# Attention and experts in one block, with buffers and banks shared

**Profile.** The page is one execution under the profiler, slowest core; times in us unless marked ns, Lnnn a source line. Parts: engine busy times, 40 slices in busy tenths (PEclk is TensorE's granted clock), DMA queues, the critical chain, the costliest instruction groups (busy, mean ns, idle before and its releaser), DMA issues. The chain is left out here.

```text
span 685.3 us, 17032 instructions
## 1 busy us (share of the span) xinstructions
PE 528.3 (77%) x6014; PEld 458.9 (67%) x6014; DVE 442.7 (65%) x1494; ACT 285.6 (42%) x658; POOL 271.7 (40%) x320
## 2 busy tenths in 40 slices
PE   0888989999898697988968888661079999999930
PEld 0777778787677575866857666551079998989820
DVE  2368768877886845778758297654137877777730
ACT  2444335434525434335444252120036766666640
POOL 2123221212113534112363210375304777777773
PEclk9999999999999989999999899855569999999985
DMA  4210001010100101000111000011642222221100
GB/s 132 103 32 18 25 9 33 27 32 9 33 25 25 40 25 48 25 9 25 48 42 32 10 17 17 18 43 40 143 94 65 72 74 80 65 76 51 32 18 0
DMA packets 36801, 29.29 MB, mean 43 GB/s; under 512 B 5948, under 2 KB 34119, under 8 KB 36464
## 3 DMA queue, kind: packets, MB, share of 16 engines
q1 hardware_dynamic: 29616, 18.73, 9.7%
q0 software_dynamic: 4992, 8.54, 3.9%
q10 hardware_dynamic: 2112, 0.95, 0.7%
HBM read 17.70 MB, written 12.31 MB: 44 GB/s over the span
## 5 line engine op out<-in xcount | busy, mean ns | idle before, releaser
L807 POOL TENSOR_TENSOR qk_tok<-rot_a,rot_b 128x512 f32<-128x512 f32 x32 | 40.5, 1267 | 191.8 <-PE ps_vg L556 139.3
L1196 POOL DMA_INDIRECT out_y<-yo,hx x92 | 90.7, 986 | 33.1 <-issue 32.8
L926 DVE TENSOR_TENSOR s<-ps_s,consts 128x512 f32<-128x512 f32 x128 | 83.2, 682 | 0.7 <-PE ps_s L567 0.7
L723 ACT ACTIVATE q_par<-ps_qk,consts 128x256 f32<-128x256 f32 x64 | 26.8, 471 | 133.5 <-PE ps_qk L575 133.5
L292 POOL DMA_INDIRECT scratch<-h,row x64 | 62.9, 983 | 30.6 <-issue 18.3
L1242 DVE SCALAR_TENSOR_TENSOR a_sb<-g_sb,hx,ps_gu 128x128 f32<-128x128 f32 x184 | 55.3, 342 | 29.9 <-ACT g_sb L1167 29.9
L1091 PE MATMUL ps_gu<-wide_hi,hT_hi 128*128 x184 | 60.6, 329 | 1.6 <-DVE hT_lo L1232 1.6
L1112 PE MATMUL ps_y<-down,aT 128*128 x368 | 50.4, 280 | 10.8 <-ACT aT L1172 10.3
L819 POOL TENSOR_TENSOR ln_r<-ln_v,minus_half 128x4 f32<-128x4 f32 x16 | 16.5, 1033 | 102.8 <-DVE ln_v L173 102.8
L575 PE MATMUL ps_qk<-consts,qk_tok 128*128 128x128 f32 x128 | 23.9, 315 | 42.5 <-POOL qk_tok L807 42.5
L943 DVE TENSOR_TENSOR gated<-og,ps_t 128x512 f32<-128x512 f32 x30 | 20.6, 688 | 55.1 <-PE ps_t L621 55.1
(11 more groups left out here) (166 smaller groups left out, 1486.3 us busy)
## 6 DMA issues: line engine op xcount, KB each, us to landing
hx<-scratch SPq DMA_DIRECT2D x92, 66.0 KB, 1.9
xT<-in_xT SPq DMA_DIRECT2D x32, 128.0 KB, 2.7
x_tok<-in_x SPq DMA_DIRECT2D x16, 256.0 KB, 2.8
out_y<-yo,hx POOLq DMA_INDIRECT x92, 2.3
wide<-in_gu SPq DMA_DIRECT2D x1, 1024.0 KB, 5.0
down<-in_dp SPq DMA_DIRECT2D x1, 1024.0 KB, 7.0
scratch<-h,row POOLq DMA_INDIRECT x64, 2.3
scratch<-pad SPq DMA_DIRECT2D x15, 66.0 KB
```

The source lines that it names most:

```text
L807: pool.tensor_tensor(qk_tok[n % 2][:].rearrange("p c d -> p (c d)"), rot_a[:], rot_b[:], ALU.add).then_inc(qktok_done, 1)
L926: dve.tensor_tensor(s32[(n + 1) % 2][g][:].rearrange("p (r i) -> p r i", i=P), ps_s[g][:].rearrange("p (r i) -> p r i", i=P), causal_mask, ...
L1196: pool.indirect_dma_start(args["out"], bass.IndirectOffsetOnAxis(ap=hx[q % HX][:, c, D + 2:D + 3].bitcast(I32), axis=0), yo[q % YO][:, c, ...
```

**Starting point.**

| what | value |
|---|---|
| time, median of 3 runs | 687.19 us (686.94 to 687.22) |
| profiled execution | 687.09 us, span 685.3 us |
| TensorE busy, 30 to 430 us (attention) | 346.87 of 400 us, granted clock 0.96 |
| VectorE / ScalarE / GpSimd busy there | 289.17 / 162.20 / 111.63 us |
| TensorE busy, 470 to 500 us (the seam) | 0.62 of 30 us, granted clock 0.50 |
| TensorE busy, 520 to 660 us (experts) | 128.28 of 140 us, granted clock 1.00 |
| VectorE / ScalarE / GpSimd busy there | 104.69 / 91.10 / 105.37 us |
| GpSimd, power of one group to that of the next | 651.53 to 658.28 us: 6.75 us |

**Task.**

```python
def attention(x):                       # 8 heads, key width 16, value width 32
    q, k, v, g = x @ wq, x @ wk * 16 ** -0.5, x @ wv, x @ wg
    qr, kr = rotate(q), rotate(k)       # by sin and cos of the position
    qk = einsum("bhik,bhjk->bhij", qr, kr) * mask      # causal, decays with distance
    qk = qk / clip(abs(qk.sum(-1, keepdims=True)), 1.0, None)
    out = einsum("bhij,bhjd->bihd", qk, v)
    out = out * rsqrt(mean(out * out, -1) + eps)
    return (silu(g) * out) @ wo

def experts(h):
    top_v, top_i = top_k(softmax(h @ router_weight.T), 2)
    weights = top_v / top_v.sum(-1)
    return sum(w_e * (silu(gate_e(h)) * up_e(h)) @ down_e.T for each chosen e)

x = layernorm(x + attention(x))
x = layernorm(x + experts(x))
```

**Modification.** Most of the changed lines are only indented anew, as each engine's program becomes a function, and one block calls attention's and then the experts' for each engine. Besides: the expert stage takes its buffers from attention's and its matmul banks from attention's eight; `qk_tok` has three buffers; the first two long router batches scatter two rows a pair; TensorE computes the values before it transposes q and k, and ScalarE squares before it copies them; the batch before the last counts in another bank, without a wait for the logits; the padding addresses are cast right after the last placing; ScalarE writes 10 of the paddings and the table after them, SyncE 18; the second layer norm's last step goes from ScalarE to VectorE as one operation per tile, and GpSimd's product for its shift goes.

```diff
-    qk_tok = [sb(f"qk_tok{i}", [P, 2, 2 * D], F32) for i in range(2)]
+    qk_tok = [sb(f"qk_tok{i}", [P, 2, 2 * D], F32) for i in range(3)]
...
                 if main and odd:
                     transpose_h1(n)
-                if ahead:
-                    transpose_qk(n + 2)
                 if main:
                     values(n)
                 if ahead:
+                    transpose_qk(n + 2)
                     project_v(n + 2)
+                batch = batch_at(n, 2)
+                if batch is late_batch:
+                    batch.prefix(pe, ps_s[3], ident)
                 if not odd:
                     project_logits(n)
-                batch = batch_at(n, 2)
-                if batch:
+                if batch and batch is not late_batch:
                     pe.wait_ge(lg_read, tail(n)[2] + 1)
                     batch.prefix(pe, ps_t, ident)
...
-                if ahead:
-                    upper_qk(n + 2)
                 if main:
                     square(n)
                 if ahead:
+                    upper_qk(n + 2)
+                if ahead:
                     read_v(n + 2)
...
                     pool.wait_ge(rope_done, 2 * (n + 3))
-                    wait(pool, kv_done, n + 1)
-                    pool.tensor_tensor(qk_tok[n % 2][:].rearrange("p c d -> p (c d)"), rot_a[:], rot_b[:], ALU.add
+                    wait(pool, kv_done, n)
+                    pool.tensor_tensor(qk_tok[(n + 2) % 3][:].rearrange("p c d -> p (c d)"), rot_a[:], rot_b[:], ALU.add
                                        ).then_inc(qktok_done, 1)
...
-                for lag in range(3, 7):
+                for lag in range(3, 11):
                     batch = batch_at(n, lag)
-                    if batch and 4 * (lag - 3) < batch.n:
-                        batch.scatter(pool, 4 * (lag - 3), 4 * (lag - 2))
+                    if batch:
+                        each = 2 if batch.last <= NCH // 2 else 4
+                        if each * (lag - 3) < batch.n:
+                            batch.scatter(pool, each * (lag - 3), each * (lag - 2))
...
             routers[-1].place(dve, ps_t)
+            dve.wait_ge(placed, 2 * len(BATCHES))
+            dve.tensor_copy(T["pad_row"][:], T["count"][:]).then_inc(T["pad_known"], 1)
             routers[-1].weights(dve)
             routers[-1].row(dve)
...
-    hx = [sb(f"hx{i}", [P, 4, ROW], F32) for i in range(HX)]
+    rows_in = [T[name][:, i * 4 * ROW:(i + 1) * 4 * ROW].rearrange("p (c r) -> p c r", r=ROW)
+               for name in ("cos", "sin", "wide") for i in range(3)]
+    hx = rows_in[0:HX]
...
-            sp.wait_ge(table_chain, 1)
+            sp.wait_ge(T["pad_known"], 1)
             _, rows = nc.values_load_multi_w_load_instructions(
-                pad_row[0:1, NCLASS // 2:], engines=(ENGINE.SP,), min_val=0, max_val=NCLASS * REGION - P,
+                pad_row[0:1, ACT_PADS:], engines=(ENGINE.SP,), min_val=0, max_val=NCLASS * REGION - P,
...
-            act.wait_ge(table_chain, TABLE_LINKS)
-            act.dma_start(table[:].rearrange("o (t f) -> o t f", f=3), table_i[0:TILES, :]).then_inc(table_loaded, 16)
+            act.wait_ge(T["pad_known"], 1)
             _, rows = nc.values_load_multi_w_load_instructions(
-                pad_row[0:1, 0:NCLASS // 2], engines=(ENGINE.Activation,), min_val=0, max_val=NCLASS * REGION - P,
+                pad_row[0:1, 0:ACT_PADS], engines=(ENGINE.Activation,), min_val=0, max_val=NCLASS * REGION - P,
                 skip_runtime_bounds_check_because=BOUND)
             for r in rows:
                 act.dma_start(T["scratch"][ds(r, P), :], T["pad"][:]).then_inc(padded, 16)
+            act.wait_ge(table_chain, TABLE_LINKS)
+            act.dma_start(table[:].rearrange("o (t f) -> o t f", f=3), table_i[0:TILES, :]).then_inc(table_loaded, 16)
...
-                for c in range(4):
-                    act.activation(yo[q % YO][:, c, :], z[q % 2][:, c, :], ACT.Identity, scale=ln_r[q % 2][:, c:c + 1],
-                                   bias=ln_shift[q % 2][:, c:c + 1]).then_inc(y_done, 1)
...
-                pool.wait_ge(ln_r_done, 2 * q + 1)
-                pool.tensor_tensor(ln_shift[i][:], ln_mv[i][:, :, 0], ln_r[i][:], ALU.mult).then_inc(ln_r_done, 1)
...
+        def normalise(q):
+            dve.wait_ge(ln_r_done, q + 1)
+            if q >= YO:
+                dve.wait_ge(stored[(q - YO) % HX], 64 * ((q - YO) // HX + 1))
+            for c in range(4):
+                dve.tensor_scalar(yo[q % YO][:, c, :], z[q % 2][:, c, :], ln_mv[q % 2][:, c, 0:1],
+                                  ln_r[q % 2][:, c:c + 1], ALU.subtract, ALU.mult).then_inc(y_done, 1)
...
+            if s % 4 == 1 and 0 <= (s - 9) // 4 < QUADS:
+                normalise((s - 9) // 4)
```

More of the change, by code:

```diff
@@ L402, in attention @@
     o_sq = [sb(f"o_sq{i}", [P, 4 * P], F32) for i in range(2)]
-    og = [sb(f"og{i}", [P, 4 * P], F32) for i in range(PAIRS)]
+    og = T["og"] = [sb(f"og{i}", [P, 4 * P], F32) for i in range(PAIRS)]
     stats = [sb(f"stats{i}", [P, 4, 2 * H], F32) for i in range(2)]
@@ L407, in attention @@
     rms_wide = [sb(f"rms_wide{i}", [P, 4 * P], F32) for i in range(2)]
-    gated = [sb(f"gated{i}", [P, 4 * P], F32) for i in range(2)]
+    gated = T["gated"] = [sb(f"gated{i}", [P, 4 * P], F32) for i in range(2)]
     resid = sb("resid", [P, 4, D], F32)
@@ L474, in states_by @@
         return (POS - 1) * (m // POS) + m % POS
[L476 to L563, removed]
@@ new lines, in tensor_program, with three_pass, project_qk, project_v @@
+    def tensor_program(pe):
+        def three_pass(out, w_hi, w_lo, x_hi, x_lo, first=True, last=True):
+            pe.matmul(out, w_hi, x_hi, start=first, stop=False)
+            pe.matmul(out, w_hi, x_lo, start=False, stop=False)
+            return pe.matmul(out, w_lo, x_hi, start=False, stop=last)
+        def project_qk(n):
+            i = n % 2
+            pe.wait_ge(xhi_done, n + 1)
+            pe.wait_ge(xlo_done, n + 1)
+            wait(pe, qk_read, 4 * n)
+            for c in range(2):
+                x = slice(c * P, (c + 1) * P)
+                mm = three_pass(ps_qk[:, c * 2 * D:(c + 1) * 2 * D], xT_hi[i][:, x], xT_lo[i][:, x],
+                                T["wall_hi"][:, 0:2 * D], T["wall_lo"][:, 0:2 * D])
+            mm.then_inc(qk_proj, 1)
+        def project_v(n):
+            i = n % 2
+            wait(pe, gate_read, n)
+            wait(pe, kv_read, n - 1)
+            for c in range(2):
+                x = slice(c * P, (c + 1) * P)
+                mm = three_pass(ps_vg[:, c * V:(c + 1) * V], xT_hi[i][:, x], xT_lo[i][:, x],
+                                T["wall_hi"][:, 2 * D:2 * D + V], T["wall_lo"][:, 2 * D:2 * D + V])
+            mm.then_inc(v_proj, 1)
+        def project_gate(n):
+            i = n % 2
+            pe.wait_ge(v_read, n + 1)
+            for k in range(2):
+                w = slice(2 * D + V + k * P, 2 * D + V + (k + 1) * P)
+                mm = three_pass(ps_vg[:, k * 2 * P:(k + 1) * 2 * P], T["wall_hi"][:, w], T["wall_lo"][:, w],
+                                xT_hi[i][:], xT_lo[i][:])
+            mm.then_inc(gate_proj, 1)
+        def update(n):
+            wait(pe, gate_read, min(n + 2, NPAIR))
+            if within(n, NPAIR):
+                k = qk_tok[n % 3]
@@ L564, in scores @@
                 for c in range(2):
                     for g in range(4):
-                        rows = slice(32 * g, 32 * g + 32)
[L567 to L583, removed]
-                for c in range(2):
[L585 to L603, removed]
@@ L1003 @@
-TABLE_LINKS = 17
-HX, YO = 9, 3
-def experts(nc, sb, ps, sem, args, T):
+                        mm = pe.matmul(ps_vg[32 * g:32 * g + 32, c * PV:(c + 1) * PV],
+                                       k[:, c, D + 32 * g:D + 32 * g + 32], v32[n % PAIRS][:, c, g, :],
+                                       start=True, stop=True, skip_group_check=True)
+                for c in range(2):
+                    mm = pe.matmul(ps_vg[:, KSUM_AT + c * P:KSUM_AT + (c + 1) * P], k[:, c, D:2 * D], tri,
+                                   start=True, stop=True, skip_group_check=True)
@@ new lines, in update @@
+            if within(n - 1, NPAIR):
+                pe.wait_ge(osq_done, n)
+                pe.wait_ge(kv_read, n)
+                i = (n - 1) % 2
+                for c in range(2):
+                    at = STATS_AT + c * 2 * H
+                    for k in range(2):
+                        pe.matmul(ps_vg[:, at + 4 * k:at + 4 * k + 4],
+                                  o_sq[i][:, (2 * k + c) * P:(2 * k + c + 1) * P], half_heads,
+                                  start=True, stop=True, skip_group_check=True)
+                    mm = pe.matmul(ps_vg[:, at + H:at + 2 * H], qk_sum[i][:, c, :], all_heads, start=True, stop=True,
+                                   skip_group_check=True)
@@ new lines, in update, with scores @@
+            mm.then_inc(kv_done, 1)
+        def scores(n):
```

(214 more changed lines are left out.)

965 lines of the change are left out of this document (417 added, 548 removed).

**After the run.** The edit saved 9.5% of the run time.

The kernel after takes 621.84 us (median of 4 runs, 620.48 to 621.94), the kernel before, beside it, 687.07 us. The ratio is 0.9052, with a 95% interval of 0.9031 to 0.9073: faster by 9.5%, or 65 us. The forecast was 647 us with a range of 632 to 664, so the gain was far larger than foretold, and outside the range.

The account below looks back on a forecast made before the run. Attention was taken as bound by TensorE (busy 346.9 of 400 us), the expert stage by GpSimd (6.75 us a group). Attention, seam and experts summed to 687.2 - 26 - 9 - 5 = 647 us, range 632 to 664.

Parts of the forecast that it names:

- the three places: Attention, about 26 us net; the seam between attention and the experts, 9 us; the expert stage, 5 us.
- should take away about 40 us: Attention: two scatters a pair, a third buffer and values ahead of transposes remove about 40 us of TensorE's waiting for GpSimd.
- Perhaps 5 us more: Attention: matmuls after a long wait for GpSimd's sum run at a lower granted clock; avoiding this gains perhaps 5 us.
- 0.6 us a pair, 32 pairs, 19 us: Attention: ScalarE copies q and k ahead of v, on which the gate projection waits; a new cost of 19 us.
- 9 us gained: Seam: with one block, paddings and scatters end near 483 us; the experts' first load starts near 487, not 496.14 us.
- 0.28 us times 23: Expert stage: GpSimd's second small operation, 0.20 us plus its gap, goes in 23 groups; 6 us, of which 5 counted.
- close to full, as foretold: Expert stage: VectorE takes over the normalisation and comes close to full, so 5 of 6 us are counted.
- The forecast way to a slower time: v's later copy costs over 1.3 us a pair (42 us), VectorE limits experts (+15 us): about 693 us; slower 0.03.

**Why the prediction was wrong in its size.**

It foretold faster, rightly, and named the three places; it was 25 us short. For attention, the seam between the blocks and the expert stage, 26 + 9 + 5 us were forecast and 47.3 + 7.4 + 10.8 us were measured between the marks of the two traces. So 21 us were missed in attention and 6 us in the expert stage, against 2 us too many at the seam. In attention the low clock was forecast 10 us too small, the new wait for v 4 us too dear, and about 5 us of busy time at full clock had no term.

The main cause of the gain is that TensorE no longer stands in the attention loop while GpSimd forms the sum of rotated q and k, and with that runs the whole loop at its full clock. The wait fell from 42.5 to 3.9 us, and the loop's mean granted clock rose from 0.96 to 1.00. Computing the values ahead of the transposes, alone and with nothing else changed, took 26.0 us off the time of the kernel before; put back alone on the kernel after, the old order of values and transposes cost 20 us, four scatters a pair in place of two cost 11 us, and two buffers for the rotated sum in place of three 8.6 us (ratios of 0.934, 0.921 and 0.918 to the kernel before on the same chip, where the kernel after has 0.905).

- **The new order, two scatters a pair and the third buffer "should take away about 40 us" of waiting.** Right: 38.6 us.
- **"Perhaps 5 us more" for the lower clock.** This is the term that failed, in its size: it was 12 to 15 us. That matmuls run slower behind such a wait was right. Keeping TensorE busy with useless transposes in nine of the waits, on the kernel before, took 12.3 us off, though it took no wait for GpSimd away. In the traces the loop's mean granted clock went from 0.96 over 377.7 us to 1.00, which prices the low clock at 15 us (8% of the stretch at half speed, half of it lost). The prediction gave no working for its 5 us; the stage's mean of 0.96 was at hand, and was not priced. The Trainium skill, page "TensorE: Matmul & The Clock Gate", section "Terms", prices throttled time at that time times one minus the granted share. By that rule 30 us at half speed cost an estimated 15 us, and the trace agrees: with the useless transposes the stretch was 14.3 us shorter (377.7 to 363.4 us), and the timed runs 12.3 us.
- **Matmuls that stop and start again.** The prediction had no term for this. Two pairs without scatters, at a granted clock of 1.00 in both kernels, keep TensorE busy for 20.67 us in place of 21.26 us with the same work, about 0.3 us a pair. Over the whole loop TensorE's busy time fell by 20 us, which leaves about 5 us for this beside the 15 us of the clock. It is read from records whose ends are modelled, and no run isolated it; that the stops are its cause is only argued.
- **"0.6 us a pair, 32 pairs, 19 us" for the later copy of v.** Right in kind, a little too dear: TensorE's wait for it rose from 7.7 to 22.3 us, 14.6 us or 0.46 us a pair. Not in the sum were 4.0 us of new waits for the state and 4.2 us of waits for `h` that went; they cancel.
- **VectorE's scaling of the state beside GpSimd's sum.** Not foreseen. With two buffers the sum waits for the update and so runs just when VectorE scales the state; the scaling then takes 1.10 us in place of 0.25 us. With the third buffer taken away the ratio to the kernel before was 0.918 in place of 0.905, 8.6 us more, although TensorE did not wait longer for the sum; it waited for what VectorE makes later, 6.6 in place of 0.8 us for `resid`, attention's result with x added.
- **"9 us gained" at the seam, with SyncE's 18 paddings going out as soon as the block's end is gone.** 7.4 us were. The padding addresses are known 7.9 us earlier, but SyncE starts to issue 5.3 us after them where 3.7 us had been the gap, and the load follows its last padding by 3.9 us. No run took the parts of the seam (one block, the earlier cast, the split of the paddings) one by one.
- **"0.28 us times 23" in the expert stage, for GpSimd's small product that goes.** Mis-sized: the operation's going freed 0.58 us a group on GpSimd (6.75 to 6.17 us), as its own wait and the longer gap behind it went too; TensorE's pace of 6.30 us was the next limit. The move of the second layer norm's last step to VectorE, alone, took 10.4 us off the kernel before. VectorE, with 114.25 of 120 us busy between 470 and 590 us, did come close to full, as foretold, and held.
- **The forecast way to a slower time**, over 1.3 us a pair of waiting for v and 7.4 us a group in the expert stage, did not occur: the wait for v grew by 0.46 us a pair, and the experts' group shrank.

**What to carry to other kernels.**

When an engine with a clock that falls behind a stop is the limit, price a wait at its length and then look at the mean granted clock of the whole stage: here 42.5 us of waits cost 12 to 15 us more through it. Work that is ready may be put ahead of work that waits, even if a third engine's copies then come later; here that alone gained 26 us, net of 19 us of new waits for v, `resid` and the state. For a small operation on an engine that sets the pace, take the distance from its neighbour before to its neighbour behind, not its own duration: 0.58 us for an operation of 0.20 us.

**What the runs showed of the hardware that was not expected.**

- Transposes that nobody needed made the kernel before 12.3 us faster (672.38 against 684.68 us), with the mean granted clock of the loop at 1.00 in place of 0.96.
- Of two waits of nearly the same length, 2.42 and 2.23 us, the same 32 matmuls took 1.94 us behind the first and 1.08 us behind the second.
- A VectorE `tensor_scalar` of 128x66 took 1.10 us beside GpSimd's addition of 128x512 and 0.24 to 0.25 us with the addition out of its way, and both ended within 0.05 us of one another.
- GpSimd's indirect DMA started 0.19 us after the end of the power of 128x4, but the product of 128x4 between the two made that gap 0.82 us: 0.63 us for an operation of 0.20 us.
